# A gated scan with a binary FFN: when group 0's root-mean-square factor is applied

## The chip, the cores and the metric

One core of a Trainium2 chip. The metric is the device time of one execution in microseconds, the median of several; lower is better. TensorE, VectorE, ScalarE, GpSimd and SyncE each work through an instruction list of their own, in order, and meet at semaphores. SyncE only issues DMAs here.

## The reference

The input x is 8 sequences of 256 tokens, 128 features; the inner width is 256, the FFN's hidden width 512. All is float32.

```python
h = x * rsqrt(mean(x * x) + 1e-5) * w_norm
u, z = split(h @ W_in.T)                       # 256 each
u = silu(u)
lam = sigmoid(u @ W_dt.T + b_dt)
s_t = lam_t * s_(t-1) + (1 - lam_t) * u_t      # along each sequence
x = layernorm(x + x + (s * silu(z)) @ W_out.T)
hid = gelu(x @ binarised(w1).T + b1)
out = layernorm(x + hid @ binarised(w2).T + b2)
```

A binarised weight is sign(w) times the mean of |w| over its row.

## The kernel before

The 2048 tokens are taken in four groups of 512 (two sequences), a group as four blocks of 128 tokens. Everything fits in SBUF; the groups overlap, and the order of the work is written out by hand, one list for each engine, at the end of each engine's block.

For a group g the steps are: `mean_squares` (VectorE; for group 2 ScalarE's `sums_of_squares`), the power -1/2 (`inverse_rms`, GpSimd), `scale_rows` (x times the factor of its token, tokens on partitions, into `xs`; VectorE, for group 3 ScalarE), `turn_x` (TensorE turns four blocks, features then lie on partitions), `norm_weight` (ScalarE: turned x times w_norm, rounded, into `hT_hi`) and `norm_weight_low` (VectorE: the remainder `hT_lo`). A product with W_in has three parts, which add up in one of four PSUM banks `wide`: low weight by `hT_hi`, high weight by `hT_hi` (both `high_products`, L523 and L524), high weight by `hT_lo` (`low_product`, L529). `win_hi` is made by ScalarE (L420), `win_lo` by VectorE (L710). ScalarE takes u and z out of `wide` with a silu (`silus`, L341) and counts `chunk_taken`. Then come the gate's product (`project_gate`, L572), tanh, `lambdas`, `drive`, `scan`, `gate_out` (VectorE), `project_out` (L586), `residual1` with the first layernorm (L808 the variance, L294 the power, L386 or L817 the scaling), the turn of x1 (L599) and the FFN (L608, L610, gelu at L341, L620).

The order of `chunk_taken` and of the four banks is fixed by the list `steps`; `nth` is the place of a product in it. A bank is written again when the product four places earlier has been taken.

Group 0 is handled apart at the start, in two halves of two blocks each: its x comes in two loads (L241, L242), and the functions with `first` in their names do half a group at a time. TensorE begins with 16 transposes of the identity (`WARM`), which nobody reads. The opening lists are:

- SyncE: x of group 0 in halves, W_in, w_norm, x1, x2, W_dt, x3, b_dt, W_out, ...
- VectorE: squares of 0, scaling of 0, `win_low`, squares of 1, `hT_lo` of 0 (two halves), scaling of 1, squares of 3, scaling of 2, `hT_lo` of 1, `scales_of_w1` (L858), ...
- ScalarE: table load, `win_hi`, `hT_hi` of 0 (two halves), squares of 2, half of b_dt, silu of u, `hT_hi` of 1, silu of z0, `wdt_hi`, silu of z1, gate of 0, ...
- TensorE: warm-up, turns of 0, products of u and z, turn of 1, the last z product, gate of 0 first half, turn of 2, gate second half, u of 1, turn of 3, ...

Of the kernel before, what the change touches and what calls it, by code (L numbers as in the profile page):

```python
# [11 lines left out]
P = 128  # L12
# [4 lines left out]
def gated_scan_then_binary_ffn(nc, x, w_norm, W_inT, W_dtT, b_dt, W_outT, w1, w1T, b1, w2, w2T, b2, out):  # L17
# [27 lines left out]
    assert len(nth) == G * (3 * C + HC)  # L45
    BANKS = 4


# [20 lines left out]

    WARM = 16  # L70

# [3 lines left out]
    def read_last(kinds, g):  # L75

        return max(i for (kind, of, c), i in nth.items() if kind in kinds and of == g) + 1

    def half_of(hT, half):
# [7 lines left out]
    with ExitStack() as ctx:  # L87
# [36 lines left out]
        b2_centred = sb("b2_centred", [P, D])  # L124
        ident = sb("ident", [P, P])
        minus_half = sb("minus_half", [P, J])

# [37 lines left out]

        turn_first = [turn[:, 0:JH * P], rows[ROW_BANKS - 1][:, 0:JH].rearrange("p j d -> p (j d)")]
        wide = [ps(f"wide{i}", [P, GT]) for i in range(BANKS)]

# [4 lines left out]
        w1_in, w1T_in, b1_in, w2_in, b2_in = (sem(n) for n in ("w1_in", "w1T_in", "b1_in", "w2_in", "b2_in"))  # L173
        zeroed = sem("zeroed")
        ident_ready = sem("ident_ready")
        power_ready = sem("power_ready")
# [58 lines left out]
        @block.sync  # L235
        def _(sp):
            def load_x(g):
                sp.dma_start(x_sb[:, g], x_dram[g]).then_inc(x_in[g], 16)


            sp.dma_start(x_sb[:, 0, 0:JH], x_dram[0][:, 0:JH]).then_inc(x_in[0], 16)  # L241
            sp.dma_start(x_sb[:, 0, JH:J], x_dram[0][:, JH:J]).then_inc(x_rest_in, 16)  # L242
            sp.dma_start(win_sb[:], W_inT).then_inc(win_in, 16)
            sp.dma_start(wnorm_sb[:], w_norm).then_inc(wnorm_in, 16)
            load_x(1)
            load_x(2)
# [77 lines left out]
        def _(act):  # L324
# [30 lines left out]
            def lambdas(g, *chunks):  # L355

                for c in chunks:
                    act.wait_ge(chunk_taken, nth["l", g, c] + 1)
                    if g >= 2:
# [29 lines left out]
            def u_high(g, c):  # L389

                act.wait_ge(chunk_taken, nth["u", g, c] + 1)
                if g - 2 in split_gate:
# [101 lines left out]
        def _(pe):  # L494
# [7 lines left out]

            def turn_x_first(half):
                for i in range(JH):
                    j = half * JH + i
                    pe.wait_ge(xs_ready[0], j + 1)
                    last = nc.tensor.transpose(turn_first[half][:, i * P:(i + 1) * P], xs[:, 0, j], ident[:])
                last.then_inc([xT_first_ready, xT_ready][half], 1)

            def bank(key):  # L510
                i = nth[key]
                if i >= BANKS:
                    pe.wait_ge(chunk_taken, i - BANKS + 1)
                return wide[i % BANKS][:]

            def high_products(kind, g, c, half=None):
# [4 lines left out]
                if half is not None:  # L521
                    dst, h = half_of(dst, half), half_of(h, half)
                nc.tensor.matmul(dst, win_lo[:, e:e + P], h, start=(half != 1), stop=False)  # L523
                nc.tensor.matmul(dst, win_hi[:, e:e + P], h, start=False, stop=False)  # L524
# [13 lines left out]

            def project_first_high(kind, *halves):

                for half in halves:
                    pe.wait_ge([hThi_first_ready, hThi_ready][half], 1)
                    for c in range(C):
                        high_products(kind, 0, c, half)

# [66 lines left out]
            def ffn_out(g, *pieces):  # L612
                pe.wait_ge(chunk_taken, read_last("h", g))
                for piece in pieces:
# [81 lines left out]
        def _(dve):  # L696
            def mean_squares(g, a=0, b=J):
# [3 lines left out]
                for j in range(a, b):  # L701
                    if n + j >= 2:
                        dve.wait_ge(meansq_ready, n + j - 1)
                    nc.vector.tensor_tensor_reduce(square[:, j % 2], x_sb[:, g, j], x_sb[:, g, j], 1.0 / D, RMS_EPS,  # L704
                                                   ALU.mult, ALU.add, meansq[:, g, j:j + 1]).then_inc(meansq_ready, 1)

            def win_low():
                dve.wait_ge(win_in, 16)
                dve.wait_ge(winhi_ready, 1)
# [20 lines left out]
            def norm_weight_low_first(half):  # L730
# [5 lines left out]
                                               ).then_inc([hTlo_first_ready, hTlo_ready][half], 1)  # L736

            def lambdas(g, *chunks):

                for c in chunks:  # L740
                    dve.wait_ge(chunk_taken, nth["l", g, c] + 1)
                    if g >= 2:
# [4 lines left out]
            def u_high(g, c):  # L747

                dve.wait_ge(chunk_taken, nth["u", g, c] + 1)
                if g - 2 in split_gate:  # L750
# [18 lines left out]
            def drive(g, *chunks):  # L769
# [3 lines left out]
                for c in chunks:  # L773
                    dve.wait_ge(chunk_taken, nth["l", g, c] + 1)
                    nc.vector.scalar_tensor_tensor(out=s[:, g % 2, c], in0=th[:, g % 2, c], scalar=1.0, in1=u[:, g, c],  # L775
# [10 lines left out]
            def gate_out(g):  # L786

                dve.wait_ge(scan_done, C * (g + 1))
                dve.wait_ge(chunk_taken, read_last("z", g))
                if g >= 2:  # L790
# [209 lines left out]
```

## Time and profile before

| | us |
|---|---|
| median of 2 runs | 70.97 (70.75 to 71.19) |
| the profiled execution | 71.08 |
| its span, first to last instruction | 69.2 |
| TensorE, VectorE, ScalarE, GpSimd busy | 62.2, 55.6, 49.9, 19.1 |

The span leaves out what lies before the first and after the last instruction. Busy time is summed over the span; an engine's idle time costs something only where another waits for its result. Starts are counted from the span's start. Instructions of an engine overlap at their ends, so the next start says more of a price than the duration alone. A "handover" is the time from the end of one engine's instruction to the start of the waiting one on another.

### The profile page before, as it was taken

The numbers are of one execution on the slowest core, as the hardware profiler recorded it, in microseconds if no ns is written. First come the engines' busy times: TensorE is split into PE (matmuls) and PEld (weight loads), VectorE is DVE, ScalarE is ACT, GpSimd is POOL, SyncE is SP. The second block draws the span as 40 slices with busy tenths as digits, with TensorE's granted clock in tenths as the row PEclk, the third lists the DMA queues.
The fourth block names the chain that finished last, engine by engine and source line by source line (L and its number), as shares of the span: only waits on it lengthen the run. The fifth ranks groups of instructions, "written<-read, shape, count | busy, mean of one in ns | idle before, by whom it ended". The sixth has DMA issues, their size and how long they took to land.

```text
span 69.2 us, 1216 instructions
## 1 busy us (share of the span) xinstructions
PE 62.2 (90%) x376; PEld 51.7 (75%) x376; DVE 55.6 (80%) x169; ACT 49.9 (72%) x99; POOL 19.1 (28%) x29
## 2 busy tenths in 40 slices
PE   1995999999999999999999999997999999999600
PEld 1972894568547897896886997995989999899500
DVE  0246989999999999999999799999896619927860
ACT  5106869999997998969999996956759631993100
POOL 5053489000000000840340000650506100734630
PEclk9999999999999999999999999999999999999999
DMA  0889994000000000000000000000000130003714
GB/s 0 180 242 267 335 350 106 0 0 0 0 5 0 0 9 0 0 0 5 0 0 0 0 0 0 9 0 0 0 0 0 40 111 0 0 9 95 213 34 118
DMA packets 6359, 3.68 MB, mean 53 GB/s; under 512 B 721, under 2 KB 5969, under 8 KB 6353
## 3 DMA queue, kind: packets, MB, share of 16 engines
q1 hardware_dynamic: 6352, 3.61, 18.5%
q8 instruction: 3, 0.05, 0.3%
q14 instruction: 4, 0.02, 0.1%
HBM read 2.56 MB, written 1.05 MB: 52 GB/s over the span
## 4 chain that ended last, share of the span: by engine, by line
PE 70%; DVE 8%; POOL 6%; DMA 4%; issue 4%; ACT 2%; POOLq 1%; SPq 1%; DVEq 0%
PE rows L620 13%; PE wide L572 10%; PE rows L586 8%; PE wide L523 6%; PE wide L529 6%; PE wide L524 5%; DMA x_sb<-in_x 4%; PE turn L599 3%; PE wide L610 3%; PE wide L608 3%; PE wide L561 3%; PE wide L560 3%; PE wide L564 3%; POOL rstd L294 2%; PE turn L500 2%
## 5 line engine op out<-in xcount | busy, mean ns | idle before, releaser
L620 PEld LDWEIGHTS rows<-bw2T,hid 128*128 128x128 f32 x128 | 14.8, 192 | 0.3
L620 PE MATMUL rows<-bw2T,hid 128*128 128x128 f32 x128 | 15.0, 275 | 0.0
L294 POOL TENSOR_TENSOR rstd<-vare,minus_half 128x4 f32<-128x4 f32 x4 | 5.8, 1456 | 30.3 <-DVE vare L808 30.3
L341 ACT ACTIVATE hid<-wide,b_sb,alpha 128x512 f32<-128x512 f32 x16 | 11.6, 777 | 3.4 <-PE wide L610 3.3
L783 DVE TENSOR_TENSOR_SCAN s<-lam,s 128x512 f32<-128x512 f32 x8 | 9.7, 1217 | 0.0
L303 POOL TENSOR_TENSOR rstd<-vare,minus_half 128x2 f32<-128x2 f32 (+2 forms) x7 | 5.4, 784 | 11.1 <-DVE vare L845 11.1
L523 PE MATMUL wide<-hT_hi,win_lo 128*128 128x512 f32 (+1 forms) x20 | 7.8, 406 | 0.2 <-issue 0.2
L586 PEld LDWEIGHTS rows<-wout_sb,gated 128*128 128x128 f32 x64 | 7.7, 192 | 0.3
L586 PE MATMUL rows<-wout_sb,gated 128*128 128x128 f32 x64 | 7.8, 275 | 0.0
L572 PE MATMUL wide<-u,wdt_sb 128*128 128x512 f32 x16 | 7.4, 597 | 0.0
L608 PE MATMUL wide<-x1T_hi,sign 128*128 128x512 f32 x16 | 6.7, 421 | 0.0
L524 PE MATMUL wide<-hT_hi,win_hi 128*128 128x512 f32 (+1 forms) x20 | 6.7, 347 | 0.0
L287 POOL TENSOR_TENSOR rms_inv<-meansq,minus_half 128x4 f32<-128x4 f32 (+1 forms) x5 | 5.3, 1050 | 4.8 <-DVE meansq L704 4.5
L529 PE MATMUL wide<-hT_lo,win_hi 128*128 128x512 f32 x16 | 6.3, 405 | 0.1
L610 PE MATMUL wide<-x1T_lo,sign 128*128 128x512 f32 x16 | 6.3, 396 | 0.0
L341 ACT ACTIVATE th<-wide,half_bdt 128x512 f32<-128x512 f32 x8 | 5.5, 682 | 0.6 <-PE wide L572 0.4
L704 DVE CUSTOM_DVE_ANT_0 square<-x_sb 128x128 f32<-128x128 f32 x12 | 2.9, 287 | 3.8 <-DMA x_sb<-in_x 3.8
L775 DVE SCALAR_TENSOR_TENSOR s<-th,u 128x512 f32<-128x512 f32 x8 | 5.3, 678 | 0.0
L386 ACT ACTIVATE x<-v,shift,rstd 128x128 f32<-128x128 f32 x10 | 4.3, 487 | 1.4 <-POOL shift L298 1.4
L638 PE MATMUL wide<-ident 128*128 128x128 f32 x16 | 3.6, 420 | 1.5 <-POOL ident L270 1.5
L341 ACT ACTIVATE u<-wide 128x512 f32<-128x512 f32 x8 | 4.6, 594 | 0.4 <-PE wide L529 0.2
L792 DVE SCALAR_TENSOR_TENSOR gated<-s,z 128x1024 f32<-128x1024 f32 x4 | 4.9, 1220 | 0.0
(80 smaller groups left out, 118.1 us busy)
## 6 DMA issues: line engine op xcount, KB each, us to landing
x_sb<-in_x SPq DMA_DIRECT2D x3, 256.0 KB, 4.2
w_sb<-in_w SPq DMA_DIRECT2D x2, 256.0 KB, 4.8
out_y<-y SPq DMA_DIRECT2D x2, 256.0 KB, 2.3
out_y<-y SPq DMA_DIRECT2D x4, 128.0 KB, 1.8
x_sb<-in_x SPq DMA_DIRECT2D x2, 128.0 KB, 2.6
win_sb<-in_W_inT SPq DMA_DIRECT2D x1, 256.0 KB, 3.3
wdt_sb<-in_W_dtT SPq DMA_DIRECT2D x1, 256.0 KB, 4.5
w1T_sb<-in_w1T SPq DMA_DIRECT2D x1, 256.0 KB, 4.7
```

Source lines behind the costliest of these rows:

```text
L294: nc.gpsimd.tensor_tensor(rstd1[:, g], vare1[:, g], minus_half[:], ALU.pow).then_inc(rstd1_ready, 1)
L303: nc.gpsimd.tensor_tensor(rstd2[:, g, a:b], vare2[:, g, a:b], minus_half[:, a:b], ALU.pow).then_inc(rstd2_ready, 1)
L341: nc.scalar.activation(dst, wide[i % BANKS][:], func, **more).then_inc(chunk_taken, 1)
L523: nc.tensor.matmul(dst, win_lo[:, e:e + P], h, start=(half != 1), stop=False)
L524: nc.tensor.matmul(dst, win_hi[:, e:e + P], h, start=False, stop=False)
L529: nc.tensor.matmul(wide[nth[kind, g, c] % BANKS][:], win_hi[:, e:e + P], hT_lo[:, g % 2], start=False, stop=True).then_inc(chunk_ready, 1)
L572: last = nc.tensor.matmul(dst, wdt_sb[:, k, c * P:(c + 1) * P], u[:, g, k], start=(k == 0), stop=(k == C - 1))
L586: last = nc.tensor.matmul(rows[n % ROW_BANKS][:, j], gated[:, g % 2, k, j * P:(j + 1) * P], wout_sb[:, k], start=(k == 0), stop=(k == C - 1))
L608: nc.tensor.matmul(dst, w, x1T_hi[:, g % 2], start=True, stop=False)
L610: nc.tensor.matmul(dst, w, x1T_lo[:, g % 2], start=False, stop=True).then_inc(chunk_ready, 1)
L620: last = nc.tensor.matmul(rows[n % ROW_BANKS][:, j - a], hid[:, g % 2, c, j * P:(j + 1) * P], bw2T[:, c], start=(c == 0), stop=(c == HC - 1))
L783: nc.vector.tensor_tensor_scan(s[:, g % 2, c], lam[:, g % 2, c], s[:, g % 2, c], 0.0, ALU.mult, ALU.subtract).then_inc(scan_done, 1)
```

## The change

For group 0 alone, x is no longer scaled by its factor before it is turned. The raw x is turned as soon as it lands, weighted and split, and multiplied with W_in. The factor of each token, which lies on partitions, is spread by four f32 products with the identity (`spread_rms`) so that it lies along the columns on every partition; ScalarE copies it to SBUF (`keep_rms_row`); VectorE multiplies each of the four products (u0, u1, z0, z1) by it while taking it out of PSUM (`scale_first`), and ScalarE applies silu to the result in SBUF (`first_silus`). `win_hi` is now made by VectorE. W_in and w_norm are issued first on ScalarE's queue, ahead of its table load; on SyncE's the later loads move up and W_dt and b_dt change places with their neighbours. The warm-up is five f32 products of a zeroed tile (VectorE's memset) instead of 16 transposes, with two more transposes after the turns. The products of group 0 are ordered anew: all with the high weight first, those with the low weight later, the spread in between. VectorE's squares of group 1 come after `hT_lo` of group 0, its `hT_lo` of 1 before the scaling of 2. The counts of `chunk_taken` leave out group 0's four.

```diff
 SyncE
             sp.dma_start(x_sb[:, 0, JH:J], x_dram[0][:, JH:J]).then_inc(x_rest_in, 16)
-            sp.dma_start(win_sb[:], W_inT).then_inc(win_in, 16)
-            sp.dma_start(wnorm_sb[:], w_norm).then_inc(wnorm_in, 16)
             load_x(1)
+            sp.dma_start(wdt_sb[:], W_dtT.rearrange("(c p) n -> p c n", p=P)).then_inc(wdt_in, 16)
             load_x(2)
-            sp.dma_start(wdt_sb[:], W_dtT.rearrange("(c p) n -> p c n", p=P)).then_inc(wdt_in, 16)
+            sp.dma_start(bdt_sb[:], b_dt).then_inc(bdt_in, 16)
             load_x(3)
-            sp.dma_start(bdt_sb[:], b_dt).then_inc(bdt_in, 16)
 ScalarE
+            def keep_rms_row():
+                act.wait_ge(rms_spread, 1)
+                nc.scalar.activation(rms_row[:], rms_spread_rows, ACT.Copy).then_inc(rms_row_ready, 1)
+            def first_silus(kind, *chunks):
+                dst = {"u": u, "z": z}[kind]
+                for c in chunks:
+                    i = nth[kind, 0, c]
+                    act.wait_ge(raw_taken, i + 1)
+                    nc.scalar.activation(dst[:, 0, c], raw[:, i], ACT.Silu).then_inc(first_ready, 1)
...
+            act.dma_start(win_sb[:], W_inT).then_inc(win_in, 16)
+            act.dma_start(wnorm_sb[:], w_norm).then_inc(wnorm_in, 16)
             nc.scalar.preload_act_table(ACT.Silu)
-            act.wait_ge(win_in, 16)
-            nc.scalar.activation(win_hi[:], win_sb[:], ACT.Copy).then_inc(winhi_ready, 1)
             act.wait_ge(wnorm_in, 16)
             norm_weight_first(0)
             norm_weight_first(1)
+            keep_rms_row()
             sums_of_squares(2)
             act.wait_ge(bdt_in, 16)
             nc.scalar.activation(half_bdt[:], bdt_sb[:], ACT.Copy, scale=0.5).then_inc(half_bdt_ready, 1)
-            silus("u", 0, 0, 1)
+            first_silus("u", 0, 1)
             norm_weight(1)
-            silus("z", 0, 0)
+            first_silus("z", 0)
...
-            silus("z", 0, 1)
+            first_silus("z", 1)
 TensorE
             def turn_x_first(half):
+                pe.wait_ge([x_in[0], x_rest_in][half], 16)
                 for i in range(JH):
                     j = half * JH + i
-                    pe.wait_ge(xs_ready[0], j + 1)
-                    last = nc.tensor.transpose(turn_first[half][:, i * P:(i + 1) * P], xs[:, 0, j], ident[:])
+                    last = nc.tensor.transpose(turn_first[half][:, i * P:(i + 1) * P], x_sb[:, 0, j], ident[:])
...
+            def spread_rms():
+                for j in range(J):
+                    pe.wait_ge(rms_ready, j + 1)
+                    last = nc.tensor.matmul(rms_spread_rows[:, j * P:(j + 1) * P],
+                                            rms_inv[:, 0, j:j + 1].to_broadcast([P, P]), ident[:], start=True, stop=True)
+                last.then_inc(rms_spread, 1)
...
             def project_gate(g, *chunks):
-                pe.wait_ge(chunk_taken, read_last("u", g))
+                if g == 0:
+                    pe.wait_ge(first_ready, C)
+                else:
+                    pe.wait_ge(chunk_taken, taken(read_last("u", g) - 1))
...
+            pe.wait_ge(warm_ready, 1)
+            for i in range(WARM):
+                nc.tensor.matmul(wide[0][:, 0:P], warm[:], warm[:], start=True, stop=True)
             pe.wait_ge(ident_ready, 1)
-            for i in range(WARM):
-                nc.tensor.transpose(wide[0][:, 0:P], ident[:], ident[:])
             turn_x_first(0)
             turn_x_first(1)
+            for i in range(WARM_MORE):
+                nc.tensor.transpose(wide[0][:, 0:P], ident[:], ident[:])
             pe.wait_ge(winhi_ready, 1)
-            pe.wait_ge(winlo_ready, 1)
-            project_first_high("u", 0, 1)
-            project_first_high("z", 0)
+            project_first_high("u")
+            project_first_high("z")
+            project_first_weight_low("u")
+            spread_rms()
             project_first_low("u", 0, 1)
-            project_first_high("z", 1)
-            project_first_low("z", 0)
+            project_first_weight_low("z")
+            project_first_low("z", 0, 1)
             turn_x(1)
-            project_first_low("z", 1)
 VectorE
+            def scale_first(kind, *chunks):
+                dve.wait_ge(rms_row_ready, 1)
+                for c in chunks:
+                    i = nth[kind, 0, c]
+                    dve.wait_ge(chunk_ready, i + 1)
+                    nc.vector.tensor_tensor(raw[:, i], wide[i][:], rms_row[:], ALU.mult).then_inc(raw_taken, 1)
...
+            nc.vector.memset(warm[:], 0.0).then_inc(warm_ready, 1)
             mean_squares(0, 0, 2)
             mean_squares(0, 2, 4)
-            scale_rows(0, 0, 2)
-            scale_rows(0, 2, 4)
+            win_high()
             win_low()
-            mean_squares(1)
             dve.wait_ge(wnorm_in, 16)
             norm_weight_low_first(0)
             norm_weight_low_first(1)
+            mean_squares(1)
+            scale_first("u", 0, 1)
             scale_rows(1)
+            scale_first("z", 0, 1)
             mean_squares(3)
+            norm_weight_low(1)
             scale_rows(2)
-            norm_weight_low(1)
             scales_of_w1()
```

## Rows read from the trace of the kernel before

**Rows 1.** Busy time by stretch (count), then granted clock, DMA share, GB/s.

```profile
core 0: us, PE busy (x) PEld busy (x) DVE busy (x) ACT busy (x) POOL busy (x), PEclk, DMA share, GB/s
4.30:11.90 7.60, 6.55 (x36) 4.63 (x35) 6.34 (x28) 5.41 (x17) 4.44 (x5) 1.00 0.90 266
11.90:38.80 26.90, 26.86 (x131) 20.02 (x130) 26.41 (x56) 25.14 (x48) 3.86 (x5) 1.00 0.00 1
```

**Rows 2.** The chain of waits: start, duration, what.

```profile
1.21 3.09 DMA x_sb<-in_x
...
7.44 0.12 PE wide L523
...
10.72 1.86 PE wide L572 x4
...
23.51 1.79 PE rows L586 x16
...
32.63 0.66 PE turn L599 x4
```

**Rows 3.** VectorE's timeline to 12 us: start, duration, instruction, idle before and its cause.

```profile
4.32 0.29 DVE L704 CUSTOM_DVE_ANT_0 square<-x_sb 128x128 f32<-128x128 f32 x1 [0.94 <-DMA x_sb<-in_x]
...
4.54 0.29 DVE L704 CUSTOM_DVE_ANT_0 square<-x_sb 128x128 f32<-128x128 f32 x1
...
5.84 0.43 DVE L717 TENSOR_TENSOR xs<-x_sb,rms_inv 128x256 f32<-128x256 f32 x1 [0.67 <-POOL rms_inv L287]
6.18 0.68 DVE L710 TENSOR_TENSOR win_lo<-win_sb,win_hi 128x512 fp32r<-128x512 f32 x1
...
8.97 0.71 DVE L717 TENSOR_TENSOR xs<-x_sb,rms_inv 128x512 f32<-128x512 f32 x1 [0.47 <-POOL rms_inv L287]
...
11.24 0.75 DVE L726 SCALAR_TENSOR_TENSOR hT_lo<-turn,wnorm_sb,hT_hi 128x512 fp32r<-128x512 f32 x1
11.91 0.67 DVE L858 TENSOR_REDUCE sum<-w_sb 128x4 f32<-128x512 f32 x1
```

**Rows 4.** ScalarE's timeline, the opening and the x1 of group 0.

```profile
5.03 0.63 ACT L420 ACTIVATE win_hi<-win_sb 128x512 fp32r<-128x512 f32 x1 [3.02 <-DMA win_sb<-in_W_inT]
5.77 0.47 ACT L335 ACTIVATE hT_hi<-turn,wnorm_sb 128x256 fp32r<-128x256 f32 x1
...
7.44 0.31 ACT L371 ACTIVATE square_s<-x_sb 128x128 f32<-128x128 f32 x1 [0.18 <-DMA x_sb<-in_x]
...
9.35 0.20 ACT L426 ACTIVATE half_bdt<-bdt_sb 128x2 f32<-128x2 f32 x1 [0.62 <-DMA bdt_sb<-in_b_dt]
9.46 1.07 ACT L341 ACTIVATE u<-wide 128x512 f32<-128x512 f32 x2
...
30.35 0.88 ACT L386 ACTIVATE x<-v,shift,rstd 128x128 f32<-128x128 f32 x2 [0.61 <-POOL shift L298]
...
31.71 0.87 ACT L386 ACTIVATE x<-v,shift,rstd 128x128 f32<-128x128 f32 x2
```

**Rows 5.** TensorE's timeline to the first product with W_in.

```profile
1.51 3.60 PE L638 MATMUL wide<-ident 128*128 128x128 f32 x16 [1.51 <-POOL ident L270]
5.22 0.45 PE L507 MATMUL turn<-ident,xs 128*128 128x128 f32 x2
...
6.96 0.36 PE L523 MATMUL wide<-hT_hi,win_lo 128*128 128x256 f32 x1 [0.21 <-issue]
```

**Rows 6.** Groups by line and form: count, then busy us and mean ns, idle before.

```profile
L824 DVE TENSOR_TENSOR x1T_lo<-turn,x1T_hi 128x512 fp32r<-128x512 f32 x4 | 2.7, 685 | 2.1 <-ACT x1T_hi L400 2.0
...
L744 DVE TENSOR_SCALAR lam<-th 128x510 f32<-128x510 f32 x1 | 0.4, 419 | 0.0
...
L400 ACT ACTIVATE x1T_hi<-turn 128x512 fp32r<-128x512 f32 x4 | 2.4, 590 | 2.2 <-PE turn L599 2.2
```

**Rows 7.** DMA issues: count, KB each, median us from issue to landing.

```profile
win_sb<-in_W_inT SPq DMA_DIRECT2D x1, 256.0 KB, 3.3
...
wnorm_sb<-in_w_norm SPq DMA_DIRECT2D x1, 0.5 KB, 3.0
```

**Rows 8.** GpSimd's power before the first layernorm: duration ns, smallest, median and largest.

```profile
L294 POOL TENSOR_TENSOR rstd<-vare,minus_half x4: 1006/1419/1982, 27.9 to 52.5; 128x4 f32<-128x4 f32 x4
```

More of the change, by code:

```diff
@@ L46, in gated_scan_then_binary_ffn @@
     BANKS = 4
+    FIRST = 2 * C
+    assert FIRST == BANKS
     PIECES = [[(0, 4)], [(0, 4)], [(0, 2), (2, 4)], [(0, 2), (2, 3), (3, 4)]]
@@ L68, in gated_scan_then_binary_ffn @@
     split_gate = {2, 3}
-    WARM = 16
+    WARM = 5
+    WARM_MORE = 2
     def unit(kind, g, piece=0):
@@ L77, in read_last, with taken @@
         return max(i for (kind, of, c), i in nth.items() if kind in kinds and of == g) + 1
+    def taken(i):
+        return i + 1 - FIRST
     def half_of(hT, half):
@@ L125, in gated_scan_then_binary_ffn @@
         ident = sb("ident", [P, P])
+        warm = sb("warm", [P, P])
+        rms_row = sb("rms_row", [P, GT])
+        raw = sb("raw", [P, 2 * C, GT])
         minus_half = sb("minus_half", [P, J])
@@ L166, in gated_scan_then_binary_ffn @@
         turn_first = [turn[:, 0:JH * P], rows[ROW_BANKS - 1][:, 0:JH].rearrange("p j d -> p (j d)")]
+        rms_spread_rows = rows[0].rearrange("p j d -> p (j d)")
         wide = [ps(f"wide{i}", [P, GT]) for i in range(BANKS)]
@@ L174, in gated_scan_then_binary_ffn @@
         zeroed = sem("zeroed")
+        warm_ready = sem("warm_ready")
+        rms_spread = sem("rms_spread")
+        rms_row_ready = sem("rms_row_ready")
+        raw_taken = sem("raw_taken")
+        first_ready = sem("first_ready")
         ident_ready = sem("ident_ready")
@@ L357, in lambdas @@
                 for c in chunks:
-                    act.wait_ge(chunk_taken, nth["l", g, c] + 1)
+                    act.wait_ge(chunk_taken, taken(nth["l", g, c]))
                     if g >= 2:
@@ L389, in u_high @@
             def u_high(g, c):
-                act.wait_ge(chunk_taken, nth["u", g, c] + 1)
+                act.wait_ge(chunk_taken, taken(nth["u", g, c]))
                 if g - 2 in split_gate:
@@ L511, in bank, with high_products @@
                 i = nth[key]
-                if i >= BANKS:
-                    pe.wait_ge(chunk_taken, i - BANKS + 1)
+                if BANKS <= i < BANKS + FIRST:
+                    pe.wait_ge(raw_taken, i - BANKS + 1)
+                elif i >= BANKS + FIRST:
+                    pe.wait_ge(chunk_taken, taken(i - BANKS))
                 return wide[i % BANKS][:]
-            def high_products(kind, g, c, half=None):
+            def high_products(kind, g, c):
                 e = "uz".index(kind) * INNER + c * P
                 dst, h = bank((kind, g, c)), hT_hi[:, g % 2]
-                if half is not None:
-                    dst, h = half_of(dst, half), half_of(h, half)
-                nc.tensor.matmul(dst, win_lo[:, e:e + P], h, start=(half != 1), stop=False)
+                nc.tensor.matmul(dst, win_lo[:, e:e + P], h, start=True, stop=False)
                 nc.tensor.matmul(dst, win_hi[:, e:e + P], h, start=False, stop=False)
@@ L537, in project_in, with project_first_high, project_first_weight_low @@
                     low_product(kind, g, c)
-            def project_first_high(kind, *halves):
-                for half in halves:
+            def project_first_high(kind):
+                for half in range(2):
                     pe.wait_ge([hThi_first_ready, hThi_ready][half], 1)
                     for c in range(C):
-                        high_products(kind, 0, c, half)
+                        e = "uz".index(kind) * INNER + c * P
+                        nc.tensor.matmul(half_of(wide[nth[kind, 0, c]], half), win_hi[:, e:e + P],
+                                         half_of(hT_hi[:, 0], half), start=(half == 0), stop=False)
+            def project_first_weight_low(kind):
+                pe.wait_ge(winlo_ready, 1)
+                for c in range(C):
+                    e = "uz".index(kind) * INNER + c * P
+                    nc.tensor.matmul(wide[nth[kind, 0, c]][:], win_lo[:, e:e + P], hT_hi[:, 0], start=False, stop=False)
+            def spread_rms():
[4 more added lines that the diff above has]
+                last.then_inc(rms_spread, 1)
             def project_first_low(kind, *chunks):
@@ L612, in ffn_out @@
             def ffn_out(g, *pieces):
-                pe.wait_ge(chunk_taken, read_last("h", g))
+                pe.wait_ge(chunk_taken, taken(read_last("h", g) - 1))
                 for piece in pieces:
@@ L705, in mean_squares, with win_high @@
                                                    ALU.mult, ALU.add, meansq[:, g, j:j + 1]).then_inc(meansq_ready, 1)
+            def win_high():
+                dve.wait_ge(win_in, 16)
+                nc.vector.tensor_copy(win_hi[:], win_sb[:]).then_inc(winhi_ready, 1)
             def win_low():
-                dve.wait_ge(win_in, 16)
                 dve.wait_ge(winhi_ready, 1)
@@ L747, in u_high @@
             def u_high(g, c):
-                dve.wait_ge(chunk_taken, nth["u", g, c] + 1)
+                dve.wait_ge(chunk_taken, taken(nth["u", g, c]))
                 if g - 2 in split_gate:
@@ L773, in drive @@
                 for c in chunks:
-                    dve.wait_ge(chunk_taken, nth["l", g, c] + 1)
+                    dve.wait_ge(chunk_taken, taken(nth["l", g, c]))
                     nc.vector.scalar_tensor_tensor(out=s[:, g % 2, c], in0=th[:, g % 2, c], scalar=1.0, in1=u[:, g, c],
@@ L788, in gate_out @@
                 dve.wait_ge(scan_done, C * (g + 1))
-                dve.wait_ge(chunk_taken, read_last("z", g))
+                if g == 0:
+                    dve.wait_ge(first_ready, 2 * C)
+                else:
+                    dve.wait_ge(chunk_taken, taken(read_last("z", g) - 1))
                 if g >= 2:
```

2 lines of the change are left out of this document (1 added, 1 removed).

## The prediction

> **What bounds the kernel now.** A busy share of the whole span is a mean over stages with different limits, so I read the busy time by stretch first. Between 11.9 and 38.8 us TensorE has work for 26.86 of 26.90 us and VectorE for 26.41; before that, between 4.3 and 11.9, VectorE has 6.34 of 7.60 [rows 1]. So from 12 us on two engines run side by side without a gap. Next the chain of waits. It names TensorE through most of that stretch, but look at the turn of x1 at 32.63: TensorE gets there with no idle time [rows 2], and ScalarE, which makes that x1 out of VectorE's statistics, had finished it at 31.71 + 0.87 = 32.58 [rows 4]. VectorE's results are as late as TensorE's own. Last, the timelines of the first 12 us for what starts these two engines. Nothing in 11.9 to 38.8 waits for a DMA. A delay that both engines carry at 12 us goes to the end undiminished; a delay of one alone goes as far as the next handover.
>
> **The opening.** Now VectorE gets the rest of x at 4.32; two squares, the power on GpSimd (VectorE idle 0.67), the scaling at 5.84, the turn and ScalarE's hT_hi follow, and the first product starts at 6.96 [rows 3, 5]. W_in isn't last: win_hi is done at 5.66 [rows 4] and win_lo at 6.86 [rows 3].
>
> The change takes the power and the scaling out of that path. The load of W_in moves from third on SyncE's queue to first on ScalarE's, which is about 1.0 us earlier, and there competes with the rest of x. Now x's rest lands 3.09 us after its issue [rows 2], W_in 3.3 and wnorm 3.0 after theirs [rows 7]. Bounds for the rest of x are 4.1 (W_in sooner out of the way) and 5.1 (the two land together, as W_in does now at 5.03 [rows 4]); I take 4.5, nearer to its own row. Then: two turns 0.44 and ScalarE's half of hT_hi 0.47 [rows 4, 5], with a handover of some 0.03 to each, 4.5 + 0.97 = 5.47. Beside it VectorE does two squares, 0.22 from start to start [rows 3], and the cast of W_in. That cast has no row; the nearest in kind, one source and one result in SBUF at 510 elements, takes 0.42, the two-source form 0.69 [rows 6]. I take 0.42: 4.5 + 0.43 + 0.42 = 5.35. So hT_hi is last, and products start at 5.47 instead of 6.96. wnorm lands near 1.2 + 3.0 = 4.2, ahead of its use at 5.0. ScalarE's table load moves behind the two issues; ScalarE's idle 3.02 us hides it [rows 4]. If that cover were gone it would cost about 1 us.
>
> The Trainium skill, DMA: Bandwidth & Descriptors, section "Queues, rings and completion order", says that each DMA engine alternates, packet by packet, between SyncE's ring and ScalarE's. By that rule W_in takes half of the bandwidth from the start and x's rest lands with it, near 5.0; the time would be 73.3 in place of 72.8. All loads of this trace are in one queue, so no row of it shows two.
>
> TensorE then does eight products of W_in's high part at 256 columns, 0.115 from one to the next [rows 2], 0.92; two low-weight products of u at 512 columns, twice that each, 0.47; and the spread, which is new. Its price is that of four f32 products of 128 by 128. The output projection issues eight of these (four blocks by two halves) and the trace counts 16 instructions in 1.79 us [rows 2]: two instructions and 0.224 a product, so 0.90 for four (0.45 is the lower bound, if one pass did). The last one ends some 0.16 after its turn in the row. The spread is there at 5.47 + 0.92 + 0.47 + 0.90 + 0.16 = 7.92. ScalarE copies it to SBUF, 0.59 for 512 elements out of PSUM [rows 6], and with a handover on each side VectorE can begin at 8.55. The u products end at 8.4 and z's at 9.3, each before VectorE comes to it.
>
> **VectorE from there.** Ahead of the row it has win_lo (0.60 to the next start), two halves of hT_lo (0.8 together) and four squares (0.87) [rows 3]. It ends these at about 7.6 and waits some 0.95 us. Behind the wait are queued, in this order: two multiplications for u, the scaling of group 1, two for z, the squares of group 3, hT_lo of group 1, the scaling of group 2. TensorE's turns of groups 1 and 2 wait for these last three kinds. A multiplication of 512 of PSUM by SBUF has its like in the subtraction at 0.685 [rows 6], whose successor can start 0.08 before its end, as one sees at hT_lo (0.75, the next starts 0.67 later) [rows 3]; so four cost 4 x 0.60 = 2.40. (Bounds: 0.33, the rate of the one-source form, and 0.67, the scalar form's.) The others cost 0.63 + 0.87 + 0.67 + 0.60 = 2.77 [rows 3]. The reduction of w1 then starts at 8.55 + 5.17 = 13.72 instead of 11.91: VectorE is 1.81 late. By sums: the change removes two scalings of 256, 0.70, and adds 2.40 and a cast of 0.34, net 2.04. VectorE has 1.26 idle in this stretch [rows 1] to pay with, but waits 0.95 again, for the row. Even with no idle at all it would be 0.8 late. The memset of the warm-up tile is ahead of x and free.
>
> **TensorE and ScalarE there.** ScalarE has, in order, the row, the squares of group 2 with the bias (7.44 to 8.73, and 0.11), and the silu of u, 1.07 for two [rows 4]: 8.52 + 1.40 + 1.07 = 10.99. So the gate of group 0 starts at 11.0, now at 10.72 [rows 2], and ends at 12.9. The turn of group 2, which now starts right after it at 10.72 + 1.86 = 12.58, needs VectorE's scaling of group 2, ready at 13.8 to 13.9. TensorE idles about 1 us and is then 1.35 late.
>
> **The handovers after.** The x1 of group 0 has no slack, as said, so there TensorE takes over VectorE's 1.8. Something can come back: ScalarE is idle 0.61 before that x1, waiting for GpSimd's power and shift [rows 4], and powers of this form took between 1.01 and 1.98 us [rows 8]. If this one is short, only TensorE's own 1.35 stays; such scatter can also add 0.5 in front of a later x1. SyncE's x loads move up by 0.5 to 1.0 us, and b_dt's by more; the last of them to be waited for now was b_dt's, at 9.35 [rows 4], so nothing is gained or lost.
>
> **Sum.** The profiled execution took 71.08 (its span 69.2); with 1.8 it takes 72.9. It lies 0.11 above the median of 70.97, so I forecast 72.8, 2.6% slower.
>
> **Rivals.** (a) The lateness stays small. x's rest lands at 4.1, the spread costs 0.45, the power is short. The row is then in SBUF at 7.7, VectorE is 0.95 late and TensorE 0.5 to 0.9: 71.3 to 72.3. For it: powers scatter, and VectorE's lateness is only 0.5 us more than TensorE's. Against it: every f32 product of the trace but the turns is two instructions. Chance 0.25.
> (b) Faster: the head start of 1.5 us passes through to the gate and to all that follows, 70.97 - 1.5 = 69.5. The point that decides is when the row is in SBUF: at 6.75 VectorE isn't late at all, each 0.1 later costs 0.1, and a gain of 1.5 needs 5.3. For it: the busiest engine does start earlier. Against it: the row comes 3.1 us after the first product, and the net work of 2.04 exceeds VectorE's idle of 1.26. Chance 0.05.
> (c) TensorE is at its lower clock when the products start. Now sixteen transposes fill it from 1.51, 0.217 apart, which for their 0.11 at 5.22 is half rate: 1.2 GHz, then 2.4, though the granted clock reads 1.00 in all stretches shown [rows 1, 5]. The new warm-up does five f32 products from about 0.9 to 3.1, then come gaps of 0.2 and 0.8 us around the first turn. If the lower level lasts 3.3 us from 5.47, as it did now from the first work, the row comes 1.6 us later: 74.5. Chance 0.10. The Trainium skill, TensorE: Matmul & The Clock Gate, section "What's actually happening", says that the throttled state is the default and that activity releases it, which speaks for this rival.
> The forecast itself has 0.60.
>
> **Range and chances.** The low end, 71.3, is (a) at its most favourable. The high end, 74.5, is (c), or x's rest at 5.1 (0.6) with the multiplications at 0.67 and a long power (0.3 + 0.5). A difference of under 2%, 1.4 us, can't be told from no change here. Faster by more than that is (b), 0.05; within it are (a) and the lower edge of the forecast, 0.30; slower has the rest, 0.65.
>
> **What would show it.** The first product near 5.5; eight instructions of the spread in 0.9 us; VectorE idle before its first multiplication, near 8.55, for ScalarE's row; four multiplications of 0.69; the reduction of w1 near 13.7; TensorE idle for about 1 us before the turn of group 2; the turn of x1 of group 0 at 34.4 instead of 32.63. I am wrong if the loads land well before 4.3, if the multiplications hide behind something I count as busy, or if a later stretch has slack that the busy times don't show.

## The result and the profile after

The changed kernel takes 74.68 us (median of 11 runs, 74.17 to 75.56) against 71.15 (10 runs, 70.75 to 71.42) for the kernel before: 1.0473 times as long, 95% interval 1.044 to 1.0506. The profiled execution took 74.82, its span is 73.0 against 69.2. Ratios below are to the kernel before on the same chip; where a kernel's runs fall into two clusters, the ratio is that of the undisturbed ones, so it can be lower than the ratio of the medians.

TensorE's timeline of the changed kernel, up to the second turn (start, duration, instruction, idle before it):

```profile
1.03 2.50 PE L685 MATMUL wide<-warm 128*128 128x128 f32 x10 [1.03 <-DVE warm L953]
4.64 0.66 PE L535 MATMUL turn<-ident,x_sb 128*128 128x128 f32 x2 [1.10 <-DMA x_sb<-in_x]
5.09 0.63 PE L535 MATMUL rows<-ident,x_sb 128*128 128x128 f32 x2
5.52 0.64 PE L690 MATMUL wide<-ident 128*128 128x128 f32 x2
6.02 2.04 PE L572 MATMUL wide<-hT_hi,win_hi 128*128 128x256 f32 x8
7.87 1.05 PE L580 MATMUL wide<-hT_hi,win_lo 128*128 128x512 f32 x2
8.72 1.21 PE L586 MATMUL rows<-ident,rms_inv 128*128 128x128 f32 x8
...
12.63 0.63 PE L528 MATMUL turn<-ident,xs 128*128 128x128 f32 x4 [1.30 <-DVE xs L770]
...
15.94 0.63 PE L528 MATMUL turn<-ident,xs 128*128 128x128 f32 x4 [0.96 <-DVE xs L770]
```

The first product starts at 6.02, 0.94 earlier than before [rows 5], but look at the pace. Eight products of 256 columns take 1.85 us from the first start to the next line's, 0.23 each, twice the 0.115 that the prediction took from the kernel before; the two low-weight products take 0.85 in place of 0.47. Both are TensorE at 1.2 GHz. The eight spread instructions take 0.97 (0.90 was priced); with nine warm-up products, below, they take 0.81, so they are at 2.4 GHz but for the first. Each pair of transposes starts 0.43 to 0.50 after the one before it, twice the 0.22 of the high level, so turns and the two extra transposes alone fill 4.64 to 6.02.

VectorE's timeline, then ScalarE's copy of the row and the load of W_in with its time from issue (at 0.72) to landing:

```profile
4.53 0.29 DVE L754 CUSTOM_DVE_ANT_0 square<-x_sb 128x128 f32<-128x128 f32 x1 [3.55 <-DMA x_sb<-in_x]
...
4.98 0.29 DVE L754 CUSTOM_DVE_ANT_0 square<-x_sb 128x128 f32<-128x128 f32 x1
...
5.41 0.42 DVE L759 CAST win_hi<-win_sb 128x512 fp32r<-128x512 f32 x1
...
10.60 1.29 DVE L797 TENSOR_TENSOR raw<-wide,rms_row 128x512 f32<-128x512 f32 x2 [2.41 <-ACT rms_row L365]
11.80 0.68 DVE L770 TENSOR_TENSOR xs<-x_sb,rms_inv 128x512 f32<-128x512 f32 x1
...
15.71 0.68 DVE L922 TENSOR_REDUCE sum<-w_sb 128x4 f32<-128x512 f32 x1
```

```profile
9.97 0.60 ACT L365 ACTIVATE rms_row<-rows 128x512 f32<-128x512 f32 x1 [3.72 <-PE rows L586]
```

```profile
win_sb<-in_W_inT ACTq DMA_DIRECT2D x1, 256.0 KB, 3.5
```

x's first half comes only at 4.53; its rest is there by 4.98, because the third square follows the second without a wait worth the name. W_in has landed before both, at 0.72 + 3.5 = 4.2. VectorE then waits 2.41 us for the row of factors. The reduction of w1 starts at 15.71, 3.80 later than in [rows 3]. The rest of the kernel is the old one moved by that amount. The busy times by stretch, the columns as in [rows 1], of 26.9 us from that reduction on, and a piece of the chain of waits:

```profile
15.70:42.60 26.90, 26.52 (x129) 19.85 (x130) 26.41 (x56) 24.32 (x46) 3.58 (x4) 1.00 0.01 1
```

```profile
36.44 0.66 PE turn L646 x4
```

VectorE has the same 26.41 as in [rows 1], and the turn of x1 of group 0 starts at 36.44, 3.81 after that of [rows 2]. The span grew by 3.8. Nothing is given back on the way.

### The profile page after: what moved, and what is told of

It is laid out like the page before. It is cut to its first block, busy times and chain, and to the rows that moved or that the text cites. A ratio compares the mean times of both kernels' runs of the same rounds, so it can differ in the third digit from the quotient of the medians.

```text
span 73.0 us, 1219 instructions
## 1 busy us (share of the span) xinstructions
PE 64.1 (88%) x376; PEld 53.0 (73%) x376; DVE 57.7 (79%) x173; ACT 49.8 (68%) x99; POOL 19.4 (27%) x29
## 4 chain that ended last, share of the span: by engine, by line
PE 30%; DVE 21%; POOL 8%; issue 6%; ACT 4%; POOLq 1%; DVEq 0%
PE rows L667 12%; DVE s L844 6%; POOL rstd L308 5%; PE turn L646 3%; PE wide L657 3%; PE wide L655 3%; ACT x L413 3%; PE rows L633 2%; DVE stats L867 2%; DVE s L836 2%; DVE u_lo L821 2%; POOL rstd L317 2%; DVE v L863 2%; POOL shift L312 1%; PE rows L678 1%
## 5 line engine op out<-in xcount | busy, mean ns | idle before, releaser
L550 PE MATMUL wide<-hT_hi,win_lo 128*128 128x512 f32 x12 | 5.8, 484 | 0.0
L551 PE MATMUL wide<-hT_hi,win_hi 128*128 128x512 f32 x12 | 4.7, 394 | 0.0
L619 PEld LDWEIGHTS wide<-u,wdt_sb 128*128 128x128 f32 x16 | 2.9, 190 | 2.5 <-issue 2.4
L903 DVE TENSOR_TENSOR v<-x1b,rows 128x256 f32<-128x256 f32 (+2 forms) x7 | 3.2, 456 | 1.8 <-PE rows L667 1.8
```

What stands on the lines that cost most here:

```text
L619: last = nc.tensor.matmul(dst, wdt_sb[:, k, c * P:(c + 1) * P], u[:, g, k], start=(k == 0), stop=(k == C - 1))
```

## The experiments

**Nine warm-up products instead of five.**

```diff
-    WARM = 5
+    WARM = 9
```

> The changed kernel with nine warm-up products instead of five, so that TensorE has work from 1.0 to about 4.9 us. Theory (the row of factors is late because TensorE's eight high products and two low-weight products run at the lower clock, 1.2 GHz): they take 0.92 and 0.47 instead of 1.85 and 0.85, but the turns start 0.4 to 0.5 later behind the longer warm-up; the row, now in SBUF at 10.60, comes near 9.6 and the time falls by about 1.0, to 73.7. Rival (the loads alone are to blame): nothing falls, or the time rises by the 0.4 that the warm-up overruns the landing.

Measured: 73.61 us (4 runs, 73.21 to 73.88), ratio 1.0348 (1.0299 to 1.0397), span 71.6. TensorE, then VectorE:

```profile
1.03 3.74 PE L685 MATMUL wide<-warm 128*128 128x128 f32 x18 [1.03 <-DVE warm L953]
4.62 0.41 PE L535 MATMUL turn<-ident,x_sb 128*128 128x128 f32 x2
...
5.92 1.19 PE L572 MATMUL wide<-hT_hi,win_hi 128*128 128x256 f32 x8 [0.23 <-DVE win_hi L759]
6.95 0.62 PE L580 MATMUL wide<-hT_hi,win_lo 128*128 128x512 f32 x2
7.41 1.06 PE L586 MATMUL rows<-ident,rms_inv 128*128 128x128 f32 x8
```

```profile
9.13 1.29 DVE L797 TENSOR_TENSOR raw<-wide,rms_row 128x512 f32<-128x512 f32 x2 [0.90 <-ACT rms_row L365]
...
14.24 0.68 DVE L922 TENSOR_REDUCE sum<-w_sb 128x4 f32<-128x512 f32 x1
14.96 0.17 DVE L925 TENSOR_SCALAR alpha<-sum 128x4 f32<-128x4 f32 x1
```

With the gap filled the ten products take 1.49 us instead of 2.70. The row comes 1.47 earlier, so does the reduction of w1, and the span is 1.4 shorter; the medians differ by 1.1, as expected, and the intervals of the two ratios are apart. The clock's part of the loss is thus shown: 1.2 us in the products, the rest ahead of them and in the spread. Note what the clock doesn't give back: the first product starts at 5.92, only 0.10 earlier, and waits for `win_hi`, which VectorE makes after four squares that can't begin before x lands at 4.5.

**A gap in the kernel before.**

```diff
-    WARM = 16
+    WARM = 10
```

> The kernel before with ten transposes of warm-up instead of sixteen: TensorE is idle from about 3.7 to 5.2 us, a gap like that of the changed kernel. Theory (the gap keeps TensorE at 1.2 GHz for the first products): the products from 6.96 on are 0.23 apart instead of 0.115 for 1.5 to 2 us, and 0.7 to 1.0 us is lost, 71.9. Rival (the clock rises a fixed time after the first work, gap or not): the products are 0.115 apart and the time is the same within 0.2.

Measured: 71.83 us (9 runs) against 71.06, ratio 1.0115 (1.0082 to 1.0148). TensorE:

```profile
1.51 2.39 PE L638 MATMUL wide<-ident 128*128 128x128 f32 x10 [1.51 <-POOL ident L270]
4.99 0.69 PE L507 MATMUL turn<-ident,xs 128*128 128x128 f32 x2 [1.09 <-DVE xs L717]
...
8.24 0.41 PE L523 MATMUL wide<-hT_hi,win_lo 128*128 128x256 f32 x1
8.45 0.41 PE L524 MATMUL wide<-hT_hi,win_hi 128*128 128x256 f32 x1
```

The same effect without any of the change: six fewer transposes, a gap of 1.09 us, and the products are still 0.21 apart at 8.45. By the medians it costs 0.8 us, as the theory had it. The profiled execution is the quickest of the nine, 71.24 us with a span of 69.5, and lost only 0.3 of span: the rest of x and W_in happened to land earlier in it, so its products start at 6.39 instead of 6.96. These landings scatter. In the five profiles in which all of these loads go out on SyncE's queue in the order of the kernel before, x's first half is there at 2.86 to 3.02, but its rest anywhere from 3.4 to 4.3.

**W_in and w_norm back in SyncE's queue.**

```diff
             sp.dma_start(x_sb[:, 0, JH:J], ...).then_inc(x_rest_in, 16)
+            sp.dma_start(win_sb[:], W_inT).then_inc(win_in, 16)
+            sp.dma_start(wnorm_sb[:], w_norm).then_inc(wnorm_in, 16)
...
-            act.dma_start(win_sb[:], W_inT).then_inc(win_in, 16)
-            act.dma_start(wnorm_sb[:], w_norm).then_inc(wnorm_in, 16)
```

> The changed kernel with W_in and w_norm back in third and fourth place on SyncE's queue. Theory (W_in on ScalarE's queue takes bandwidth from group 0's x): x's first half lands at 2.9 instead of 4.5, its rest at 4.3, W_in near 5.0, the cast ends near 5.6 and the first product starts near 5.6 instead of 6.02; the time falls by 0.4, and by up to 1.3 more if the earlier turns also raise the clock sooner. Rival (the queue makes no difference): x lands at 4.5 all the same and W_in a microsecond later than now, so the time rises by 0.3 to 0.6.

Measured: 72.81, 73.39, 74.84 and 74.92 us; ratio 1.0281 (1.0218 to 1.0343). The profiled run is that of 73.39. TensorE and ScalarE:

```profile
3.33 0.63 PE L535 MATMUL turn<-ident,x_sb 128*128 128x128 f32 x2
...
5.87 1.25 PE L572 MATMUL wide<-hT_hi,win_hi 128*128 128x256 f32 x8 [1.06 <-ACT hT_hi L351]
```

```profile
5.25 0.48 ACT L351 ACTIVATE hT_hi<-turn,wnorm_sb 128x256 fp32r<-128x256 f32 x1 [3.25 <-DMA wnorm_sb<-in_w_norm]
```

x's first half is there before the warm-up ends and TensorE goes on without the gap; the products are at the high clock. But nothing starts earlier than 5.87, because w_norm, last of the four loads, holds ScalarE until 5.25. So the separate queue did delay x, and undoing it exchanges that for a late w_norm. The runs of 74.84 and 74.92 have no profile; that they missed the high clock is the likely reading, and it isn't shown.

**The same two loads moved in the kernel before.** The edit is the reverse of the one above.

> The kernel before with nothing but W_in and w_norm issued first on ScalarE's queue. Theory (they delay the landing of group 0's x): x's first half lands near 4.5 instead of 2.9, its rest near 4.6 instead of 4.3; VectorE starts with all four squares at 4.5 and the last scaling comes 0.3 to 0.6 later; the time rises by 0.3 to 0.6, to 71.6. Rival (two queues hurt nobody): same time, or up to 0.3 less because win_hi comes sooner.

Measured: 73.02 us (10 runs, 71.89 to 74.12) against 71.25, ratio 1.0134 (1.0077 to 1.0191). VectorE, ScalarE, TensorE:

```profile
4.38 0.29 DVE L704 CUSTOM_DVE_ANT_0 square<-x_sb 128x128 f32<-128x128 f32 x1 [4.38 <-DMA x_sb<-in_x]
```

```profile
4.12 0.63 ACT L420 ACTIVATE win_hi<-win_sb 128x512 fp32r<-128x512 f32 x1 [1.13 <-DMA win_sb<-in_W_inT]
```

```profile
6.35 0.69 PE L507 MATMUL turn<-ident,xs 128*128 128x128 f32 x2 [1.17 <-DVE xs L717]
...
8.75 0.41 PE L523 MATMUL wide<-hT_hi,win_lo 128*128 128x256 f32 x1
```

W_in gains 0.9 (4.12 against 5.03 in [rows 4]), x's first half loses 1.5, and with it TensorE gets a gap of 1.17 us and slow products (0.41 each, as in the run above). The loss, 1.8 us by the medians and 0.95 by the ratio, exceeds the 0.3 to 0.6 expected: the expectation had left the clock out once more.

**VectorE's wait filled with other work.**

```diff
             mean_squares(1)
-            scale_first("u", 0, 1)
             scale_rows(1)
-            scale_first("z", 0, 1)
             mean_squares(3)
+            scale_first("u", 0, 1)
+            scale_first("z", 0, 1)
```

> The changed kernel with VectorE's scaling of group 1 and squares of group 3 ahead of the multiplications of u, in the 2.4 us in which it waits for the row. Theory (what is lost is VectorE's wait times its order: everything behind the wait is late by it): 0.60 + 0.87 of work move into the wait, the reduction of w1 starts 1.4 us earlier and the time falls by 1.3 to 1.5, to about 73.3. Rival (TensorE or ScalarE sets the pace after the row): the reduction starts earlier but the time falls by less than 0.5.

Measured: 73.85 us (4 runs), ratio 1.0421 (1.0359 to 1.0484), span 71.8. VectorE, ScalarE and TensorE:

```profile
9.20 0.69 DVE L770 TENSOR_TENSOR xs<-x_sb,rms_inv 128x512 f32<-128x512 f32 x1 [1.25 <-POOL rms_inv L301]
...
10.66 2.48 DVE L797 TENSOR_TENSOR raw<-wide,rms_row 128x512 f32<-128x512 f32 x4
...
14.48 0.68 DVE L922 TENSOR_REDUCE sum<-w_sb 128x4 f32<-128x512 f32 x1
```

```profile
9.23 0.60 ACT L365 ACTIVATE rms_row<-rows 128x512 f32<-128x512 f32 x1 [3.22 <-PE rows L586]
```

```profile
12.70 1.96 PE L619 MATMUL wide<-u,wdt_sb 128*128 128x512 f32 x4 [1.67 <-ACT u L373]
```

The reduction starts 1.23 earlier and the span is 1.2 shorter. The medians, 74.68 and 73.85, give 0.8, and the intervals of the two ratios overlap. But not all of the 1.23 is the edit's. In this execution x landed 0.24 earlier and TensorE's clock had risen by the low-weight products, so the row was in SBUF at 9.23 + 0.60 = 9.83 instead of 10.57. From the row in SBUF to the reduction it is 4.65 us, against 5.14 in the changed kernel: 0.49 is what the order is worth, not 1.4. VectorE didn't fill its wait, because the scaling of group 1 had itself to wait for GpSimd's power until 9.20; the work then ran past the row's arrival to 10.66. VectorE's order is paid for, but the expectation overlooked this wait, and in the trace the rival's "less than 0.5" fits the edit as well.

**Two more multiplications.**

```diff
+                    if kind == "z":
+                        nc.vector.tensor_tensor(s[:, 1, c], wide[i][:], rms_row[:], ALU.mult)
                     nc.vector.tensor_tensor(raw[:, i], wide[i][:], rms_row[:], ALU.mult).then_inc(raw_taken, 1)
```

> The changed kernel with each of z's two multiplications done twice, the second result into an unused tile. Theory (VectorE's order is what the rest of the kernel waits for, so its added work is paid in full): two more at 0.60 each, the reduction of w1 starts 1.2 us later, the time rises by 1.1 to 1.3, to about 75.8. Rival (TensorE is the bound after the opening): it rises by less than 0.5.

Measured: 76.22 us (4 runs, 75.46 to 76.74), ratio 1.0586 (1.0467 to 1.0705). That is 1.5 us above the changed kernel by the medians, but only 0.8 by the ratios, whose intervals overlap, so the times alone don't decide between 1.2 and the rival's 0.5. The profiled run is the slowest of them: its clock rose later still, in the midst of the spread. VectorE, and TensorE's turn of x1 of group 0:

```profile
11.25 1.29 DVE L799 TENSOR_TENSOR raw<-wide,rms_row 128x512 f32<-128x512 f32 x2 [3.04 <-ACT rms_row L365]
...
17.55 0.68 DVE L924 TENSOR_REDUCE sum<-w_sb 128x4 f32<-128x512 f32 x1
```

```profile
38.28 0.66 PE L646 MATMUL turn<-ident,x 128*128 128x128 f32 x4
```

From the row to the reduction it is 6.30 us, against 15.71 - 10.60 = 5.11 in the changed kernel: 1.19 for two multiplications, 0.60 each. And nothing of it is lost on the way: from the reduction to the turn of x1 it is 38.28 - 17.55 = 20.73 us, against 20.73 in the changed kernel and 20.72 in the kernel before. In ten of the fourteen profiles this stretch is 20.72 to 20.75 us long, whatever moved ahead of it. By the trace, the rival, TensorE as the only bound, is out.

**Three mends, and four.** The first puts W_in (not w_norm) back on SyncE's queue, uses seven warm-up products, and puts `mean_squares(3)` ahead of `scale_first("u", 0, 1)`. The second also gives the squares of group 1 to ScalarE.

> The changed kernel with three mends: W_in back in third place on SyncE's queue while w_norm is first on ScalarE's; seven warm-up products; VectorE's squares of group 3 ahead of the multiplications of u. Theory (the loss is the sum of three: a late x and w_norm, the lower clock, and VectorE's idle wait): the first product starts near 5.4, the row is in SBUF near 8.5, the reduction of w1 starts near 12.8, 0.9 us later than in the kernel before; time 72.0. Rival (the three mends overlap, each repairing the same delay): no better than the best single one, 73.6.

> The same three mends, and the squares of group 1 go from VectorE to ScalarE, which waits for the row at that time. Theory (VectorE's net work of 2.0 us is what remains): 0.87 less of it; but VectorE then waits for the row again, so the reduction of w1 comes at 12.4 to 12.7 and the time is 71.7, still not below 71.1. Rival (ScalarE's longer list makes the row or the silu of u late): 72.2 or more.

Measured: 74.29 us (ratio 1.0375, 1.0279 to 1.0472) and 74.89 (1.0483, 1.0399 to 1.0566). Both expectations missed by over 2 us. VectorE of the first, then VectorE and TensorE of the second:

```profile
6.26 0.43 DVE L759 CAST win_hi<-win_sb 128x512 fp32r<-128x512 f32 x1 [1.67 <-DMA win_sb<-in_W_inT]
...
11.68 1.29 DVE L797 TENSOR_TENSOR raw<-wide,rms_row 128x512 f32<-128x512 f32 x2 [1.02 <-ACT rms_row L366]
```

```profile
9.96 0.29 DVE L755 CUSTOM_DVE_ANT_0 square<-x_sb 128x128 f32<-128x128 f32 x1 [2.69 <-DMA x_sb<-in_x]
10.82 1.28 DVE L798 TENSOR_TENSOR raw<-wide,rms_row 128x512 f32<-128x512 f32 x2
```

```profile
12.85 0.63 PE L529 MATMUL turn<-ident,xs 128*128 128x128 f32 x4 [2.62 <-DVE xs L771]
13.32 3.24 PE L620 MATMUL wide<-u,wdt_sb 128*128 128x512 f32 x4
```

I had counted instructions and not their data. x of group 3 lands only at 9.7 to 9.9. In the second, its squares, moved up, hold the multiplications until 10.82, though the row was in SBUF at 9.48; TensorE is then idle for 2.62 us, and the gate's four instructions behind that take 3.03 us to the next start instead of the 1.86 of [rows 2], at a granted clock of 0.50 between 14 and 16 us. In the first, the squares did no harm, because the row itself came at 11.64: W_in lands at 6.26, and TensorE, idle before it for 1.07 us, is slow again. That profile is of the slowest of four runs (75.57 us); what the median of 74.29 is made of isn't shown. A list in a fixed order can be rearranged only as far as the loads allow.

**The scheme by itself.** Nine warm-up products and all loads as in the kernel before.

> The changed kernel with both its suspects put back: nine warm-up products and all loads in the order of the kernel before on SyncE's queue. Theory (what is left is the price of the scheme itself: spread, row and VectorE's 2.0 us of net work): the clock is high in every run, the row is in SBUF near 9.1 because w_norm lands near 5.2, the reduction of w1 starts 2.3 us later than in the kernel before, time 73.4 with a spread of runs below 1 us. Rival (loads and clock are all there is): 71.5.

Measured: 73.82 us (73.72 to 74.11, no spread to speak of), ratio 1.0354 (1.0282 to 1.0425). In the profiled execution the warm-up ran at the low clock to its end, as it hadn't with nine products alone; it overran x's landing (turns at 5.04, first product at 6.39, row at 9.93), and some of the products were slow too. So this run doesn't have the opening alone at the high clock that I wanted. Loads and clock aren't all there is even so: the row comes 0.80 later than with nine products alone, and taking that off the 73.82 leaves 73.0, by this estimate still 1.5 above the rival's 71.5.

**W_dt's remainder on GpSimd**, in the kernel with nine warm-up products and in the kernel before.

```diff
-            wdt_low()
...
             inverse_rms(3, 0, J)
+            pool.wait_ge(wdt_in, 16)
+            pool.wait_ge(wdthi_ready, 1)
+            nc.gpsimd.tensor_tensor(wdt_lo[:], wdt_sb[:], wdt_hi[:].bitcast(F32), ALU.subtract).then_inc(wdtlo_ready, 1)
```

> The changed kernel with nine warm-up products and with the remainder of W_dt (0.60 us of VectorE's list, behind the opening) made by GpSimd, which is idle then. Theory (VectorE is 2.3 us late there and TensorE only 1.9, so VectorE's lateness can be bought back only down to TensorE's): the time falls by 0.3 to 0.5 from the 73.6 of nine warm-up products. Rival (VectorE alone sets the pace): it falls by 0.6. Second rival (TensorE alone does): no change.

> The kernel before with the remainder of W_dt made by GpSimd. Theory (both engines run without a gap and TensorE's work is the same): within 0.3 of 71.1. Rival (VectorE alone sets the pace): 0.6 less, 70.5.

Measured: 73.47 us (ratio 1.0314, 1.0245 to 1.0382), 0.1 less than with nine products alone, which their intervals don't tell apart; and 71.56 against 71.24 (ratio 1.0047, 1.0016 to 1.0078), slightly slower and just outside the theory's 0.3. GpSimd and VectorE of the first, then VectorE of the second:

```profile
14.16 1.27 POOL L327 TENSOR_TENSOR wdt_lo<-wdt_sb,wdt_hi 128x512 fp32r<-128x512 f32 x1
```

```profile
14.93 0.53 DVE L928 TENSOR_SCALAR alpha<-sum 128x4 f32<-128x4 f32 x1
```

```profile
13.00 0.68 DVE L864 TENSOR_SCALAR alpha<-sum 128x4 f32<-128x4 f32 x1
```

VectorE's list is 0.60 shorter, but a tiny instruction of it, 0.17 in the kernel with nine products, takes 0.53 and 0.68 while GpSimd works. The most that could be gained was thus never offered. Whether TensorE's own lateness would have stopped the gain at 0.4 stays open.

**The two edits that had helped, together**: nine warm-up products and the filled wait.

> The changed kernel with nine warm-up products and VectorE's scaling of group 1 and squares of group 3 ahead of the multiplications of u: the two single edits that helped, together. Theory (VectorE's list is summed in order, with its waits): with the row already there at 9.1, the scaling of group 1 waits for GpSimd's power until 9.3, the squares end at 10.8, four multiplications at 13.2, hT_lo of 1 and the scaling of 2 at 14.4; the reduction of w1 starts at 14.4 to 14.5 against 14.24 without the reordering, so no gain: 73.5 to 73.9. Rival (each edit repairs a delay of its own and the gains add, 1.1 and 0.8): 72.8.

Measured: 74.35 us (73.83 to 74.92), ratio 1.041 (1.0295 to 1.0524); two runs took 73.83 and 73.85, two 74.84 and 74.92. The profile is of the 74.84. VectorE, TensorE, and the busy times by stretch:

```profile
14.63 0.68 DVE L922 TENSOR_REDUCE sum<-w_sb 128x4 f32<-128x512 f32 x1
```

```profile
12.86 3.55 PE L619 MATMUL wide<-u,wdt_sb 128*128 128x512 f32 x4 [2.04 <-ACT u L373]
```

```profile
10.00:12.00 2.00, 0.82 (x6) 0.42 (x4) 2.00 (x11) 1.35 (x8) 0.98 (x2) 1.00 0.28 66
12.00:14.00 2.00, 1.14 (x2) 0.64 (x3) 1.92 (x4) 2.00 (x5) 1.20 (x2) 0.77 0.00 0
14.00:16.00 2.00, 2.00 (x3) 0.57 (x2) 1.97 (x5) 0.89 (x2) 0.00 (x0) 0.50 0.00 0
```

The gains don't add. The reduction comes at 14.63, close to the 14.4 to 14.5 worked out, and later than without the reordering. The two quicker runs fit the theory. The two others are worse than that accounts for, and the rows of one say why: after 2.04 us of idleness the gate's four instructions take 3.55 us instead of the 1.86 of [rows 2], and the granted clock falls to 0.77 and then to 0.50, TensorE's lower level. No version tried beats the kernel before.

## Why the prediction was wrong

Its direction was right and its size was not: 72.8 forecast, range 71.3 to 74.5, 74.68 measured. By its own steps:

- What bounds the kernel: right. VectorE's lateness at the reduction of w1, 3.80 us, is the span's growth, 3.8, and the growth at the turn of x1, 3.81. With nine warm-up products the three are 2.33, 2.4 and 2.36 (34.99 against 32.63).
- The landing of x: wrong. I took 4.5 for the rest and didn't cost the first half at all, which I left where it was, at 2.86. It came at 4.53. That opened the gap before the turns. The same move in the kernel before delays it likewise, to 4.38, and the move back gives it back. The Trainium skill, DMA: Bandwidth & Descriptors, section "Queues, rings and completion order", whose rule I set aside for my sum, says that the engines alternate between the two queues' rings. The trace agrees in that x is held up once both queues have work: its first half took 3.8 us from issue to landing in place of 2.1, and the rest came by 4.98 where my working of the rule gave 5.0. It doesn't bear out the equal halves that I drew from the rule: W_in, twice the size of x's first half and issued at the same time, landed at 4.2, ahead of it.
- The start of the products: 5.47 forecast, 6.02 measured, 0.55 of the miss. They follow TensorE's own six transposes, at the low clock and behind x's late first half. With the clock high they still started at 5.92, behind `win_hi`, so 0.45 of the 0.55 is x's landing and 0.10 the clock.
- The products' price: the step that failed most. 0.92 + 0.47 = 1.39 was taken from rows at 2.4 GHz; 2.70 was measured, 1.31 of the miss. This is rival (c), to which I gave 0.10 and 74.5 us. I had priced it and seen the gaps of 0.2 and 0.8 us; with x's first half late the two are one of 1.10 ahead of the turns. The experiment with nine products takes 1.47 us back, and ten transposes in the kernel before bring the same slow products about.
- The spread: 0.90 and 0.16 forecast; 1.25 measured from its first start to the row's copy (9.97), so 0.17 of the miss and a handover. The copy took 0.60.
- The sum of the three, 0.55 + 1.31 + 0.17, and 0.02 in handovers is 2.05, the difference between 8.55 and the 10.60 measured for the row.
- VectorE from there: right. 5.17 forecast, 5.11 measured; the multiplications at 0.60 each, the cast at 0.42.
- TensorE: idle 0.96 before the turn of group 2 (forecast 1.0), and 1.30 before that of group 1, which I hadn't named. Both wait for VectorE's scaling.
- The handovers: GpSimd's power ahead of x1 took 1.98 in both kernels, and 1.98 or 1.99 in every profile of the experiments; it doesn't scatter from run to run, so that part of rival (a) had nothing under it. What differs is the place: the same form takes 1.98 here, 1.0 before the x1 of group 1.

In short, 1.8 of the 3.8 us is the scheme's price in VectorE's order and in the chain to the row, as forecast. That figure is what is left of the sum, not a measurement: the least lateness at the reduction in any profile of the scheme is 2.31. The other 2.0 comes with the loads' new queue and the short warm-up, of which filling the gap before the turns takes back 1.4 in the profiled execution and 1.1 in the medians. The rest, 0.5 to 0.6, fits the later landing of x, which in the profile with nine products sets the first product's start; but no run takes it back: where x came early, w_norm or W_in came late.

## What to carry to other kernels

A head start for the first products is worth nothing if the step put in its place ends in an engine whose list is already full: sum that engine's new work against its idle time, and add the wait. When a small load shares the DMA engines with a large one from another queue, cost both; the small one may be late by more than the large one is early (here 1.5 against 0.9 us). When an edit is meant to fill a wait, look at what the moved work itself waits for. And whenever work ahead of TensorE shifts, look at what it does in the gaps, because the price of each product behind them can double.

## What the runs showed of the hardware

- In six kernels TensorE's work had a gap of 0.9 to 1.2 us before the turns or the first products, and its instructions ran at half rate until some time between 7.6 and 10 us. The moment isn't the kernel's alone: with nine warm-up products and no gap the rate had doubled by 4.6 in two profiles and only between 6 and 7.5 in two others. In one kernel (all loads on SyncE's queue) a gap of 1.06 just before the products did no harm, and in another (three mends) one of 1.07 at the same place came with half rate, so the length of the gap alone doesn't decide.
- Later, at full rate, gaps of 1.30 and 1.67 us were followed by instructions at full rate, while behind gaps of 2.04 and 2.62 that ended near 12.9 the granted clock read 0.77 and 0.92 between 12 and 14 us and 0.50 between 14 and 16.
- The granted clock reads 1.00 in the opening of every profile, while the spacing of products shows half rate. There the spacing is the thing to read; the later falls do show in the granted clock.
- A 128 by 512 subtraction on GpSimd took 1.27 us, about twice VectorE's 0.68, and a 0.17 us instruction of VectorE's took 0.53 to 0.68 beside it.
